# One more wait ahead of the first gathers of a deformable-attention layer

## What was changed

One wait is added to GpSimd's program, ahead of the loop that gathers the first four tiles. The target counts ScalarE's copies up to and including the eighth "offc" part of entry 0 (48: 24 of qkv, 8 of the filtered values, 8 of queries, 8 of offset products).

```diff
             pool.wait_ge(s_edge0, 4 * 16)
             pool.wait_ge(a_rec, stored(0))
+            pool.wait_ge(a_act, taken(plan(0), after(plan(0), "offc")))
             for s in range(AHEAD):
                 pool.wait_ge(s_row[s], 16)
                 if s >= 2:
```

## What the kernel has to compute

```python
x = x + _L0_conv_ref(_gn(x), ...)
# in _L0_conv_ref, for group i of 4, dil = 2 * i + 1:
mask = jax.nn.sigmoid(conv1x1(pconv(q_img, pconv_mask_w), w_mask, b_mask))
off = conv1x1(pconv(q_img, pconv_off_w[i]), w_off[i], b_off[i])
k_list.append(deform_sample(kv[0, :, i], off, mask, dil, dil * PAD))
v_list.append(deform_sample(kv[1, :, i], off, mask, dil, dil * PAD))
...
attn = jax.nn.softmax(jnp.einsum('bgnc,bgckn->bgnk', qf, ks_), axis=-1)
out = jnp.einsum('bgnk,bgckn->bgnc', attn, vs_)
```

## Where the time went without the edit

| what | us |
|---|---|
| time before, median of 3 (lowest to highest) | 8609.87 (8607.57 to 8611.54) |
| the profiled execution | 8613.96 |
| its span | 8612.2 |
| GpSimd busy, whole span | 4662.3 (54%) |
| of it, the gathers (L548), 4608 of them | 4422.8 |
| idle before gathers, not explained by any wait ("issue") | 1404.0 |
| VectorE busy, whole span | 5661.1 (66%) |
| VectorE idle before L1125, until gathered data had landed | 1594.3 |

### One profiled run, no edit

The page is one execution under the profiler, slowest core; times in us unless marked ns, Lnnn a source line. Parts: engine busy times, 40 slices in busy tenths (PEclk is TensorE's granted clock), DMA queues, the critical chain, the costliest instruction groups (busy, mean ns, idle before and its releaser), DMA issues. The chain is left out here.

```text
span 8612.2 us, 105844 instructions
## 1 busy us (share of the span) xinstructions
PE 2780.5 (32%) x41056; PEld 2096.7 (24%) x41056; DVE 5661.1 (66%) x6268; ACT 1452.5 (17%) x3368; POOL 4662.3 (54%) x4937
## 2 busy tenths in 40 slices
PE   6121012101101012101101011100455786999997
PEld 2000000000000000000000000000343665888884
DVE  6697879786665678786555655655573774556664
ACT  1010000000100010001000011000231343444442
POOL 2777777777777777777777777775000700000000
PEclk8555555555555555555555555555778898999998
DMA  4554455355333435364333533334207343222225
GB/s 102 137 130 113 125 157 130 112 145 149 113 113 112 130 113 130 112 164 131 112 113 113 141 112 113 113 112 109 54 1 233 91 105 82 66 66 65 65 67 192
DMA packets 893253, 978.28 MB, mean 114 GB/s; under 512 B 356148, under 2 KB 715432, under 8 KB 887720
## 3 DMA queue, kind: packets, MB, share of 16 engines
q0 software_dynamic: 224032, 612.67, 24.6%
q1 hardware_dynamic: 566056, 315.88, 15.1%
q10 hardware_dynamic: 102752, 43.68, 1.8%
HBM read 801.41 MB, written 164.01 MB: 112 GB/s over the span
## 5 line engine op out<-in xcount | busy, mean ns | idle before, releaser
L548 POOL DMA_INDIRECT l_rec<-records,l_row x4608 | 4422.8, 960 | 1522.6 <-issue 1404.0
L1125 DVE TENSOR_TENSOR l_rec<-l_rec,l_psv 128x4608 f32<-128x4608 f32 x128 | 634.1, 4954 | 1595.8 <-DMA l_rec<-records,l_row 1594.3
L699 PE MATMUL l_pso<-l_wo,l_att_c 128*128 128x128 f32 x256 | 101.8, 501 | 4447.3 <-DVE l_att_t L1143 4443.6
L699 PEld LDWEIGHTS l_pso<-l_wo,l_att_c 128*128 128x128 f32 x256 | 64.1, 311 | 4513.3 <-DVE l_att_t L1143 4509.2
L1143 DVE TENSOR_REDUCE l_att_t<-l_rec 128x128 f32<-128x4608 f32 x128 | 1004.7, 7849 | 4.4
L2476 DVE COPY l3p_mix<-l3p_ps 128x512 f32<-128x512 f32 x1024 | 660.1, 687 | 508.3 <-PE l3p_ps L2357 508.3
L813 ACT ACTIVATE l_prob<-l_score,l_low 128x9 f32<-128x9 f32 x512 | 148.0, 291 | 4953.7 <-DVE l_low L1129 4953.7
L2438 ACT ACTIVATE l3p_mix<-l3p_ps 128x512 f32<-128x512 f32 x1024 | 556.8, 596 | 613.8 <-PE l3p_ps L2357 613.8
L2318 POOL COPY l3p_four<-l3p_fil 128x128 f32 (+1 forms) x64 | 18.7, 293 | 1147.9 <-PE l3p_psm L2409 1147.6
L1126 DVE TENSOR_REDUCE l_psv<-l_rec 128x144 f32<-128x4608 f32 x128 | 635.0, 4961 | 4.4
L1141 DVE TENSOR_TENSOR l_rec<-l_rec,l_psv 128x4608 f32<-128x4608 f32 x128 | 634.0, 4953 | 4.5
(11 more groups left out here) (374 smaller groups left out, 5395.5 us busy)
## 6 DMA issues: line engine op xcount, KB each, us to landing
l_rec<-records,l_row POOLq DMA_INDIRECT x4608, 2.7
l2b_w<-l_w SPq DMA_DIRECT2D x32, 1024.0 KB, 11.6
records<-l_area SPq DMA_DIRECT2D x48, 512.0 KB, 10.1
l_row<-meta SPq DMA_DIRECT2D x124, 154.0 KB, 2.3
l_x_hat<-l3a_xout ACTq DMA_DIRECT2D x32, 512.0 KB, 5.9
l3p_xin<-l_x_hat SPq DMA_DIRECT2D x128, 128.0 KB, 2.9
l_y_raw<-l3p_yr SPq DMA_DIRECT2D x64, 256.0 KB, 3.7
l3p_yin<-l_y_raw SPq DMA_DIRECT2D x128, 128.0 KB, 2.9
```

What stands on the lines that cost most here:

```text
L548: pool.indirect_dma_start(out=rec[:, r, c % HT, :], out_offset=None, in_=records[b].rearrange("r c d -> r (c d)"), in_offset=bass.Indirect ...
L699: pe.matmul(ps_p, att_c[:, :], wo0_s[:, :], start=True, stop=True).then_inc(s_proj, 1)
L1125: step(dve.tensor_tensor(keys, keys, asked.broadcast_to([P, GROUPS, TAPS * CORNERS, HC]), ALU.mult))
```

## Expected

The prediction took layers 0 and 1 to be bound by GpSimd's unbroken gather queue, with no work removed and its head delayed 29.1 us: 8609.87 + 29.1 = 8639.0 us, range 8632 to 8645.

## Measured

New time over old: 1.0037, so close to no change.

| | before | after |
|---|---|---|
| median us, 8 runs each (lowest to highest) | 8612.29 (8607.57 to 8618.01) | 8644.44 (8640.07 to 8649.09) |
| the profiled execution, and its span | 8613.96, 8612.2 | 8641.35, 8639.5 |
| first gather starts | 143.6 | 172.7 |
| last gather starts | 5970.1 | 5998.2 |
| from there to the end of the span | 2642.1 | 2641.3 |

The ratio of after to before is 1.0037, with a 95% interval of 1.0026 to 1.0048, that is 22 to 41 us slower. The difference of the medians is 8644.44 - 8612.29 = 32.2 us; that of the two profiled spans is 8639.5 - 8612.2 = 27.3 us. What follows the last gather takes as long as before: the later layers move whole.

A forecast was written before the change was run, and what follows sets the result against it.

The forecast's parts named there:

- GpSimd's queue paces the block: Layers 0 and 1: 4608 gathers form one unbroken queue on GpSimd, so whatever moves its head moves its tail.
- the delay is 29.1 us: Head of the gather queue: held from 143.6 until ScalarE's eighth copy ends at 172.52, first gather near 172.7 us.
- the strongest counter case: Gathers slowed products, stores and row numbers; half given back means about 8624, all 29 us 8610; within 0.2% had chance 0.05.
- nothing comes back in the slow stretch: 21 gathers (median 1138 ns) beside VectorE's row numbers stay slow; 23 lost gathers are made up later at 1.25 us, 28.8 us.
- VectorE's slack is enough: First tile's data lands some 20 us after VectorE is free, which its slack absorbs.
- the ring of two gathered tiles between the engines does not fill: GpSimd won't meet a full ring, since GpSimd and VectorE shift together.
- the later layers shift whole: After layers 0 and 1: the later layers start after a barrier, so they move whole with the delay.

## Afterwards

### Why the prediction was right

The main cause of the slowdown: the first two layers run at the pace of one unbroken queue of 4608 gathers on GpSimd, and the new wait starts it 29.1 us later (172.72 instead of 143.60 us). The last gather starts 5998.2 - 5970.1 = 28.1 us later, and the time rose by 32.2 us between medians, 22 to 41 by its interval. The forecast was 8639.0 us in a range of 8632 to 8645, and slower with a chance of 0.94; 8644.44 was measured, inside the range, near its upper end. Of the 5.4 us above the forecast 2.4 are the base: the sum began at 8609.87, the median of three runs of the kernel before, and eight runs gave 8612.29. The other 3.0 are the gap between 32.2 and 29.1.

**That GpSimd's queue paces the block** was read from two things: GpSimd waited 0.6 us in all for VectorE, and VectorE stood idle ahead of 113 tiles for gathered data. This held. 119 us of added VectorE work in tiles 100 to 123, without the new wait, left the time where it was (8611.02 us against 8610.39; ratio 1.0002, 0.9992 to 1.0011). With the wait kept, and 23 gathers taken out of the first four tiles, six or five from each, the time went back to that of the kernel before (8597.23 us against 8600.11; ratio 0.9997, 0.9988 to 1.0007), though VectorE's first tile still began 17.2 us late. So the loss can be paid back in gathers, at about 1.25 us each, and neither more work nor a later start of VectorE costs what the change did.

**That the delay is 29.1 us** was worked out from the end of ScalarE's eighth copy. The longest wait of GpSimd went from 117.9 to 147.0 us, which is 29.1. That it fits to 0.1 us is luck, since two small terms cancelled in it. ScalarE's eighth copy started at 171.2 us in the changed kernel, not at 171.93, and between its end (171.2 + 0.59 = 171.8) and the first gather lay 0.9 us, where the prediction had allowed 0.2. The 0.7 us are no relief from missing gathers, since the first copy, which comes before any gather in both kernels, is as much earlier (126.3 against 126.9 us); from the first copy to the eighth it takes 45.0 us before and 44.9 after. So the strongest counter case, that the gathers' own traffic slowed the products, gave back 0.1 us at most.

The group of ScalarE's eight copies, in the changed kernel (their number, lowest, median and highest ns, first and last start), shows it:

```profile
L762 ACT ACTIVATE l_area<-l_ps x8: 593/594/595, 126.3 to 171.2; 81x512 f32<-81x512 f32 x8
```

**That nothing comes back in the slow stretch** held as well. 21 gathers fall into VectorE's row numbers, up to 206 us, in both kernels. A wait for all row numbers, which takes the head past that stretch, shows that it has a price: the head was then 63.2 us later, but the queue 6.8 us shorter (in traces with the same median gather), so the last gather came 56.4 us later. In the changed kernel the queue was 5825.5 us long against 5826.5, so that only 1.0 us of the 29.1 came back.

The price shows in the timeline of the changed kernel. L926, L927 and L937 are VectorE instructions with two inputs, both in SBUF, where the tiles lie (PSUM takes TensorE's results); L924 has one input:

```profile
174.22 0.99 POOL L548 DMA_INDIRECT l_rec<-records,l_row  x1 [0.30 <-issue]
174.38 1.21 DVE L937 TENSOR_TENSOR l_area<-l_area,l_cy 128x1008 f32<-128x1008 f32 x1
...
180.38 1.21 DVE L926 TENSOR_TENSOR l_area<-l_area 128x1008 f32<-128x1008 f32 x1
180.77 1.64 POOL L548 DMA_INDIRECT l_rec<-records,l_row  x1 [0.30 <-issue]
181.62 1.21 DVE L927 TENSOR_TENSOR l_area<-l_area 128x1008 f32<-128x1008 f32 x1
182.71 0.96 POOL L548 DMA_INDIRECT l_rec<-records,l_row  x1 [0.30 <-issue]
...
185.55 0.69 DVE L924 CAST l_area<-l_area 128x1008 int32<-128x1008 f32 x1
185.94 1.14 POOL L548 DMA_INDIRECT l_rec<-records,l_row  x1 [0.30 <-issue]
```

The gather of 180.77 us takes 1.64 us, where one alone takes 0.95. It starts while L926 still has 180.38 + 1.21 - 180.77 = 0.82 us to run. The gather of 174.22, which starts ahead of L937, takes 0.99 us, and that of 182.71, which starts 0.12 us before L927 ends, 0.96. So in these rows the price is paid by a gather that starts well inside such an instruction. VectorE pays none that shows: L926 and L927 take 1.21 us also in the kernel that waits for all row numbers, where no gather runs beside them.

The Trainium skill gives a reason, in "GPSIMD Engine Reference", section "Specifications": the two engines share their interfaces to SBUF, and collide where a VectorE instruction is in a two-port mode or has two SBUF inputs. The trace agrees as far as two inputs go: the products over a tile's gathered data (TENSOR_TENSOR with one input in PSUM) and the one-input reductions leave gathers at 0.95 us. The CAST of 185.55 us has one input, and the gather beside it took 1.14; no run shows in which mode it ran. "DMA: Bandwidth & Descriptors", section "SWDGE vs HWDGE vs iDMA", adds that GpSimd writes the descriptors of its DMAs into SBUF, where VectorE's two-port mode locks it out; no run here separates those writes from the rest of a gather.

**That the wait as such is free** was not argued in the prediction, but is needed for it. The same wait ahead of the third tile's gathers, where it is long met, cost nothing that shows (8609.09 us against 8610.39; ratio 0.9998, 0.9989 to 1.0008).

**That VectorE's slack is enough and the ring of two gathered tiles between the engines does not fill** was right for the change, where both engines move together: GpSimd waited 1.2 us in all for VectorE, against 0.6. It is no general truth. When 23 gathers were taken out of the fourth tile alone, with the new wait kept, GpSimd stood 12.29 us before the full ring, and 12.7 us of the loss stayed (4 to 21 by its interval). Here the ring passed on the delay of the gathers whole, and a gain only as far as VectorE had emptied it.

**That the later layers shift whole** held: from the start of the last gather to the end of the span it is 2642.1 us before and 2641.3 after.

What stays open: the medians differ by 32.2 us, the head by 29.1 and the spans by 27.3. All three lie within the interval of 22 to 41 us, and the gaps between them are smaller than what differs between traces: over the seven of this case the part after the last gather, with the same work in all, took 2637.3 to 2647.2 us, and the gathers' own pace differs too, as the last section tells. No cause for a further cost was found.

### What to carry to other kernels

Look for the engine whose idle time is all accounted for by a fixed cost of its own, here 0.30 us of issue after each 0.95 us gather. In this case a delay of its first instruction was paid nearly in full (28.1 of 29.1 us), though over the whole kernel VectorE was busier (66% against 54%). Before forecasting that removed work comes back, follow the queue to its next limit; the ring of buffers here let a delay through whole and a gain only in part. When a late start is moved into or past a stretch in which another engine slows the queue, count the instructions that fall into the stretch on either side, not the time alone.

### What the runs showed of the hardware

Gathers were not equally long in all traces of the same work. In four of the seven traces, those of the kernel before and of the changed one among them, their median was 949 ns; in the other three, with the wait at the third tile and with the wait for all rows among them, it was 946, and the whole queue was 5812.2 us long with the wait at the third tile, against 5826.5 in the kernel before. 3 ns in each of 4608 gathers are 13.8 us, half of the effect that was studied. With one trace of each kernel it is not shown that executions differ and not the programs, but the trace with the wait at the third tile is that kernel's fastest of ten, at 8600.11 us against a median of 8609.09. So heads and tails of queues were compared only between traces with the same median, and times only within one comparison.
